# Score row of a graph layer: two four-column transposes and a trip through DRAM in place of eight broadcast transposes

## What was changed

The score column of each block is scaled by 0.8 into `si_col` by ScalarE. When four blocks are there, one transpose turns the four columns into four rows of 128 in PSUM, ScalarE copies them to SBUF, SyncE writes them to a DRAM row, waits for the write, and reads the row back on all 128 partitions into `si8`. The written orders of all engines are new. `WEIGHTS_PE`, `WEIGHTS_ACT` and `WEIGHTS_DVE` are shown, the others are reordered in the same way; only I changes in the number of its steps (two in place of eight).

```diff
-WEIGHTS_PE = ("O4 O5 T0 T1 O6 T2 J0 J1 T3 I0 O7 J2 T4 J3 T5 G0 I1 I2 I3 J4 T6 J5 G1 T7 J6 G2 I4 I5 J7 G3 I6 I7 G4 "
-              "G5 V0 G6 G7 V1 V2 V3 V4 V5 V6 V7")
-WEIGHTS_ACT = ("N0 N1 H0 H1 N2 N3 R0 R1 H2 H3 N4 N5 R2 H4 H5 R3 N6 C0 R4 H6 N7 E0 H7 R5 R6 G0 G1 R7 W0 C1 E1 E2 G2 "
-               "G3 W1 E3 W2 G4 W3 G5 G6 E4 E5 W4 W5 G7 E6 E7 W6 W7 K0 K1 K2 K3")
-WEIGHTS_DVE = ("X0 S0 X1 S1 X2 X3 S2 S3 H0 H1 X4 X5 S4 S5 X6 H2 H3 R0 S6 X7 H4 H5 S7 R1 R2 R3 R4 H6 H7 P0 R5 R6 R7 "
-               "W0 P1 P2 W1 P3 W2 W3 P4 P5 W4 W5 D0 Y0 P6 P7 W6 Y1 Y2 Y3 W7")
-WEIGHTS_POOL = "N0 N1 N2 N3 N4 N5 N6 N7 S0 S1 S2 K4 S3 K5 K6 K7 S4 S5 S6 S7 B0 B1"
-
+WEIGHTS_PE = ("O4 O5 T0 T1 O6 J0 J1 T2 T3 O7 J2 J3 T4 T5 G0 I0 J4 J5 T6 T7 G1 J6 J7 G2 I1 G3 G4 G5 G6 G7 V0 V1 V2 "
+              "V3 V4 V5 V6 V7")
+WEIGHTS_ACT = ("N0 N1 H0 H1 N2 N3 H2 H3 R0 R1 N4 N5 R2 R3 H4 H5 N6 C0 G0 N7 R4 H6 H7 R5 R6 G1 R7 C1 G2 E0 E1 G3 W0 "
+               "W1 E2 E3 E4 W2 W3 G4 E5 G5 G6 W4 W5 G7 E6 E7 W6 K0 W7 K1 K2 K3")
+WEIGHTS_DVE = ("X0 S0 X1 S1 X2 X3 S2 S3 H0 X4 H1 X5 S4 S5 X6 R0 H2 H3 S6 X7 S7 H4 H5 R1 R2 R3 H6 H7 R4 R5 R6 R7 P0 "
+               "P1 W0 W1 P2 P3 W2 W3 P4 P5 W4 W5 D0 P6 P7 W6 Y0 Y1 Y2 Y3 W7")
+WEIGHTS_POOL = "N0 N1 N2 N3 N4 N5 N6 N7 S0 S1 S2 K4 B0 K5 S3 K6 K7 S4 S5 S6 S7 B1"
...
@@ -186,6 +186,9 @@
         s0 = sb("s0", [P, 1])
         g = sb("g", [P, NB])
         sj = sb("sj", [P, NB])
+        si_col = sb("si_col", [P, NB])
+        si_rows = sb("si_rows", [BPC, 2, P])
+        si_d = nc.dram_tensor("si_row", (1, N), F32).ap()
         esj = sb("esj", [P, NB])
         den = sb("den", [P, NB])
         esi = sb("esi", [P, NB])
@@ -218,7 +221,8 @@
         ahi_done, alo_done = sem("ahi_done"), sem("alo_done")
         res_done, res_read = sem("res_done"), sem("res_read")
         den_done, rden_done, x2_done, out_done = sem("den_done"), sem("rden_done"), sem("x2_done"), sem("out_done")
-        si_done, si_read = sem("si_done"), sem("si_read")
+        sicol_done, si_done, si_read = sem("sicol_done"), sem("si_done"), sem("si_read")
+        si_written, si_loaded = sem("si_written"), [sem("si_loaded0"), sem("si_loaded1")]
         at_done, athi_done, atlo_done = sem("at_done"), sem("athi_done"), sem("atlo_done")
         esj_done, e3_done = sem("esj_done"), sem("e3_done")
         mul3_done, whi_done, wlo_done = sem("mul3_done"), sem("whi_done"), sem("wlo_done")
@@ -320,7 +324,12 @@
 
                 if more:
                     load_x(i + 1)
-                for s in range(8, 16):
+                for s in range(8, 10):
+                    freed(i, s)
+                    load_adj(i, s)
+                for c in range(2):
+                    si_row(i, c)
+                for s in range(10, 16):
                     freed(i, s)
                     load_adj(i, s)
                 if more:
@@ -329,6 +338,13 @@
                         load_adj(i + 1, s - 16)
                 for j, end in ((0, 4), (4, 8)) if more else ((0, 4), (4, 6), (6, 7), (7, 8)):
                     store(i, j, end)
+
+            def si_row(i, c):
+
+                sp.wait_ge(si_read, i * 2 + c + 1)
+                sp.dma_start(si_d[0, chunk(c)].rearrange("(j p) -> j p", p=P), si_rows[:, c]).then_inc(si_written, 16)
+                sp.wait_ge(si_written, 16 * (2 * i + c + 1))
+                sp.dma_start(si8[:, chunk(c)], si_d[:, chunk(c)].partition_broadcast(P)).then_inc(si_loaded[c], 16)
 
             def store(i, j, end):
 
@@ -505,7 +521,7 @@
                     if j >= R3_RING:
                         act.wait_ge(rlo_done, i * LNS + l * NB + j - R3_RING + 1)
                         act.wait_ge(sj_done, i * NB + j - R3_RING + 1)
-                        act.wait_ge(si_done, i * NB + j - R3_RING + 1)
+                    sc.mul(si_col[:, j:j + 1], ps[:, pj_bank(l, j), D + 1:D + 2], 0.8).then_inc(sicol_done, 1)
                     sc.copy(r3[:, j % R3_RING], ps[:, pj_bank(l, j), 0:D + 2]).then_inc(r3_done, 1)
                     sc.activation(esi[:, j:j + 1], ps[:, pj_bank(l, j), D + 1:D + 2], ACT.Exp,
                                   scale=-0.2).then_inc(esi_done, 1)
@@ -558,17 +574,17 @@
                 sc.copy(p_hi[:, t % RING], p_work[:, t % RING]).then_inc(phi_done, 1)
 
             def si_copy(i, c):
-                act.wait_ge(si_done, i * NB + (c + 1) * BPC)
-                sc.mul(si8[:, chunk(c)], ps[:, SI_BANKS[c]], 0.8).then_inc(si_read, 1)
+                act.wait_ge(si_done, i * 2 + c + 1)
+                sc.copy(si_rows[:, c], ps[0:BPC, SI_BANKS[c], 0:P]).then_inc(si_read, 1)
 
             def exp3(i, v):
                 mb, n = pair(v)
                 if v == 0:
                     act.wait_ge(res_done, i * RES + L2 + BPC)
-                    act.wait_ge(si_read, i * 2 + 1)
+                    act.wait_ge(si_loaded[0], 16 * (i + 1))
                 elif v == NV // 2:
                     act.wait_ge(res_done, i * RES + L2 + NB)
-                    act.wait_ge(si_read, i * 2 + 2)
+                    act.wait_ge(si_loaded[1], 16 * (i + 1))
                 if v < NV // 2:
                     act.wait_ge(sj_done, i * NB + mb.stop)
                     sc.activation(esj[:, mb], sj[:, mb], ACT.Exp, scale=0.2).then_inc(esj_done, 1)
@@ -1057,7 +1073,7 @@
                     elif what == "F":
                         group(i, f, j)
                     elif what == "I":
-                        si_row(i, j)
+                        si_turn(i, j)
                     elif what == "G":
                         gh(i, j)
                     elif what == "t":
@@ -1093,14 +1109,11 @@
                                  ht_hi[:, fb, chunk(c)], ht_lo[:, fb, chunk(c)], fb == 0, fb == FB - 1)
                 last.then_inc(tp_done, 1)
 
-            def si_row(i, j):
-
-                c = j // BPC
-                pe.wait_ge(r3_done, i * NB + j + 1)
-                if j % BPC == 0:
-                    pe.wait_ge(res_read, i * RES + SI_FREE[c])
-                nc.tensor.transpose(ps[:, SI_BANKS[c], blk(j % BPC)],
-                                    r3[:, j % R3_RING, D + 1:D + 2].broadcast_to([P, P]),
+            def si_turn(i, c):
+
+                pe.wait_ge(sicol_done, i * NB + BPC * (c + 1))
+                pe.wait_ge(res_read, i * RES + SI_FREE[c])
+                nc.tensor.transpose(ps[0:BPC, SI_BANKS[c], 0:P], si_col[:, BPC * c:BPC * (c + 1)],
                                     ident[:]).then_inc(si_done, 1)
 
             def gh(i, k):
```

More of the change, by code:

```diff
@@ L55 @@
             L3B: (0, 1, 2, 3, 4, 6, 0, 1)}
[L63 to L68, removed]
@@ L70 @@
-BLOCKS_PE = ("b0 b1 b2 a3 c4 d4 d5 c5 c6 d6 c7 d7 b3 f4 P0 P1 f5 f6 P2 P3 e4 e5 T0 e6 e7 f7 T1 J0 T2 P4 P5 J1 J2 "
-             "T3 P6 P7 J3 T4 F0 F1 T5 J4 F2 F3 T6 T7 J5 F4 J6 J7 F5 F6 F7")
-BLOCKS_ACT = ("N4 N5 B4 N6 B5 B6 N7 B7 A0 A1 n0 n1 H0 A2 A3 n2 H1 H2 n3 R0 H3 R1 n4 R2 n5 H4 H5 n6 R3 n7 R4 H6 H7 "
-              "R5 R6 R7")
-BLOCKS_DVE = ("x4 s4 x5 s5 x6 x7 s6 B4 s7 B5 B6 B7 A0 A1 X0 X1 S0 X2 S1 S2 X3 S3 H0 A2 A3 H1 H2 X4 R0 X5 S4 S5 H3 "
-              "R1 X6 R2 S6 X7 S7 H4 H5 R3 H6 R4 R5 H7 R6 R7")
@@ L86 @@
-WEIGHTS_POOL = "N0 N1 N2 N3 N4 N5 N6 N7 S0 S1 S2 K4 S3 K5 K6 K7 S4 S5 S6 S7 B0 B1"
-FIRST_PE = "M0 M1 b0 b1 T0 T1 c0 c1 o0 T2 +J0 T3 +J1 t0 t1 T4 T5 +J2 +S0 +S1 T6 T7 +J3 t2 t3 +S2"
-FIRST_ACT = "M0 M1 N0 N1 N2 H0 N3 H1 H2 H3 +R0 N4 N5 t0 t1 H4 N6 H5 N7 +R1 +A0 H6 H7 +R2 +E0 +R3 t2 +E1 t3"
-FIRST_DVE = ("S0 S1 S2 S3 M0 M1 C0 B0 S4 S5 G0 H0 V0 H1 S6 H2 H3 S7 +R0 t0 t1 H4 +R1 H5 H6 H7 +R2 +R3 +M0 t2 +M1 "
+FIRST_LAYER_PE = ("S0 J0 J1 S1 J2 J3 S2 S3 J4 J5 W0 W1 J6 J7 S4 S5 W2 S6 W3 W4 S7 S8 W5 S9 W6 W7 S10 S11 S12 W8 W9 S13 "
+                  "W10 S14 S15 W11 a0 W12 a1 a2 W13 W14 W15")
@@ new lines @@
+FIRST_LAYER_ACT = ("R0 A0 R1 E0 R2 R3 E1 P0 P1 E2 R4 A1 R5 P2 R6 R7 E3 E4 P3 E5 P4 A2 A3 E6 P5 E7 P6 P7 A4 E8 E9 P8 P9 "
+                   "E10 A5 A6 P10 E11 E12 P11 N0 N1 B0 E13 P12 N2 B1 B2 N3 E14 P13 P14 A7 E15 P15 B3")
+FIRST_LAYER_DVE = ("R0 R1 R2 M0 M1 R3 L0 M2 L1 R4 A0 R5 L2 A1 M3 M4 R6 L3 R7 L4 M5 A2 M6 L5 M7 L6 L7 A3 A4 M8 M9 L8 x0 "
+                   "L9 x1 s0 s1 M10 L10 M11 x2 s2 A5 x3 L11 B0 M12 s3 M13 L12 B1 B2 M14 L13 M15 L14 L15 A6 A7 B3")
+BLOCKS_PE = ("b0 b1 b2 b3 a3 d4 d5 c4 c5 d6 c6 c7 d7 f4 f5 e4 P0 P1 f6 P2 P3 e5 T0 e6 e7 f7 J0 T1 T2 P4 P5 P6 T3 "
+             "P7 J1 J2 J3 T4 T5 F0 T6 F1 J4 J5 T7 F2 F3 J6 J7 F4 F5 F6 F7")
@@ new lines @@
+BLOCKS_ACT = ("N4 N5 B4 N6 B5 B6 N7 B7 A0 A1 n0 H0 n1 A2 A3 n2 H1 H2 R0 n3 H3 R1 n4 R2 n5 n6 H4 R3 n7 H5 H6 H7 R4 "
+              "R5 R6 R7")
+BLOCKS_DVE = ("x4 s4 x5 x6 s5 s6 x7 s7 B4 B5 B6 B7 A0 A1 X0 S0 X1 S1 X2 S2 X3 S3 H0 A2 A3 X4 H1 X5 H2 S4 S5 H3 R0 "
+              "X6 X7 S6 R1 S7 R2 H4 H5 H6 R3 H7 R4 R5 R6 R7")
+WEIGHTS_PE = ("O4 O5 T0 T1 O6 J0 J1 T2 T3 O7 J2 J3 T4 T5 G0 I0 J4 J5 T6 T7 G1 J6 J7 G2 I1 G3 G4 G5 G6 G7 V0 V1 V2 "
+              "V3 V4 V5 V6 V7")
+WEIGHTS_ACT = ("N0 N1 H0 H1 N2 N3 H2 H3 R0 R1 N4 N5 R2 R3 H4 H5 N6 C0 G0 N7 R4 H6 H7 R5 R6 G1 R7 C1 G2 E0 E1 G3 W0 "
```

(17 more changed lines are left out.)

## The computation

```python
# x: (8, 1024, 256), adj: (8, 1024, 1024)
def layer3(X, A, Wv, bv, aw, ab, Wk, bk):
    Xw = X @ Wv + bv
    sj = Xw @ aw[:d, 0]
    si = Xw @ aw[d:, 0]
    e = leaky_relu(sj[:, None, :] + si[:, :, None] + ab[0], negative_slope=0.2)
    alpha_matrix = A * exp(e)
    transition = alpha_matrix / (sum(alpha_matrix, axis=-1, keepdims=True) + 1e-12)
    H, Xk = 0, X
    for k in range(3):
        H = H + Xk @ Wk[k] + bk[k]
        Xk = einsum('bij,bjd->bid', transition, Xk)
    return relu(H)
h = relu(layernorm(x))
x = x + layer3(h, adj, ...)
```

## Where the time went without the edit

| what | value |
|---|---|
| median of 3 runs | 1517.71 us (1517.66 to 1518.79) |
| profiled execution | 1517.98 us, span 1516.2 us |
| PE busy | 1504.9 us (99%), 10268 instructions |
| DVE busy | 997.8 us (66%) |
| ACT busy | 785.4 us (52%) |
| POOL busy | 409.3 us (27%) |
| granted TensorE clock | full speed in all 40 slices |
| bytes moved by DMA | 59 GB/s mean |

### One profiled run, no edit

How to read it: one execution, slowest core, us unless ns; L and a number is a source line. 1 busy time by engine, 2 the same in 40 slices (tenths; PEclk the granted TensorE clock), 3 DMA queues, 4 the chain that set the end, 5 groups by cost and what they waited for, 6 DMA issues and landing times.

```text
span 1516.2 us, 27375 instructions
## 1 busy us (share of the span) xinstructions
PE 1504.9 (99%) x10268; PEld 1393.1 (92%) x10268; DVE 997.8 (66%) x2316; ACT 785.4 (52%) x1651; POOL 409.3 (27%) x892
## 2 busy tenths in 40 slices
PE   7999999999999999999999999999999999999999
PEld 6989999899998999989998899988999899998999
DVE  5855758567684676746767476674766648666484
ACT  4634736346464564636546365453745537445381
POOL 6332131322313223222322224122240222502221
PEclk9999999999999999999999999999999999999999
DMA  4210312103121031110212012220112301221021
GB/s 139 84 56 1 112 34 79 56 9 104 43 70 57 15 98 57 57 55 25 88 56 82 31 43 71 70 97 2 56 57 70 98 1 59 68 71 57 1 76 37
DMA packets 54978, 88.79 MB, mean 59 GB/s; under 512 B 3392, under 2 KB 21440, under 8 KB 54848
## 3 DMA queue, kind: packets, MB, share of 16 engines
q1 hardware_dynamic: 54432, 86.79, 17.5%
q10 hardware_dynamic: 416, 0.26, 0.1%
HBM read 78.65 MB, written 8.39 MB: 57 GB/s over the span
## 4 chain that ended last, share of the span: by engine, by line
PE 99%; DMA 0%; DVE 0%; ACT 0%; issue 0%; ACTq 0%; POOL 0%
PE ps L899 32%; PE ps L901 32%; PE ps L900 32%; PE ps L917 3%; PE ps L1102 0%; DMA bq_raw<-bq_dram 0%; PE ps L874 0%; PE ps L887 0%; DVE ht_lo L657 0%; PE ps L895 0%; DVE t_lo L802 0%; ACT t_hi L535 0%; DVE u L751 0%; ACTq L469 0%; DVE x L754 0%
## 5 line engine op out<-in xcount | busy, mean ns | idle before, releaser
L899 PE MATMUL ps<-r_hi,a_hi 128*128 128x258 f32 (+1 forms) x1536 | 437.7, 285 | 0.0
L900 PE MATMUL ps<-r_lo,a_hi 128*128 128x256 f32 x1536 | 432.5, 282 | 0.0
L901 PE MATMUL ps<-r_hi,a_lo 128*128 128x258 f32 (+1 forms) x1536 | 432.4, 282 | 0.0
L374 POOL TENSOR_SCALAR ve<-mv 128x1 f32<-128x1 f32 x248 | 52.0, 210 | 992.5 <-DVE mv L653 983.6
L900 PEld LDWEIGHTS ps<-r_lo,a_hi 128*128 128x128 f32 x1536 | 290.7, 189 | 1.8
L899 PEld LDWEIGHTS ps<-r_hi,a_hi 128*128 128x128 f32 x1536 | 289.5, 188 | 2.2
L901 PEld LDWEIGHTS ps<-r_hi,a_lo 128*128 128x128 f32 x1536 | 290.4, 189 | 0.0
L482 ACT ACTIVATE h<-x,nmr,rstd 128x256 f32<-128x256 f32 x192 | 116.1, 609 | 198.5 <-POOL nmr L378 198.5
L657 DVE TENSOR_TENSOR ht_lo<-ps,ht_hi 128x256 fp32r<-128x256 f32 x192 | 77.3, 419 | 143.0 <-ACT ht_hi L487 141.4
L899 PE MATMUL ps<-r_hi,p_hi 128*128 128x258 f32 x512 | 144.6, 282 | 0.0
L376 POOL TENSOR_TENSOR rstd<-ve,minus_half 128x1 f32<-128x1 f32 x248 | 138.9, 560 | 20.7
(11 more groups left out here) (131 smaller groups left out, 3581.9 us busy)
## 6 DMA issues: line engine op xcount, KB each, us to landing
adj_in<-adjT_dram SPq DMA_DIRECT2D x128, 512.0 KB, 3.7
out_dram<-x SPq DMA_DIRECT2D x15, 512.0 KB, 2.9
x_in<-x_dram SPq DMA_DIRECT2D x7, 1024.0 KB, 5.7
x_in<-x_dram SPq DMA_DIRECT2D x4, 256.0 KB, 5.0
w_raw<-w_dram SPq DMA_DIRECT2D x1, 512.0 KB, 7.4
wk_raw<-wk_dram SPq DMA_DIRECT2D x1, 512.0 KB, 7.8
bk_raw<-bk_dram SPq DMA_DIRECT2D x1, 384.0 KB, 8.3
wk_raw<-wk_dram ACTq DMA_DIRECT2D x1, 256.0 KB, 3.8
```

Of the source, the lines that this page charges most:

```text
L374: gp.tensor_scalar(ve[:, j:j + 1], mv[:, j, 1:2], LN_EPS, 1.0, ALU.add, ALU.mult).then_inc(ve_done, 1)
L899: mm(out, a_hi_, b_hi, start=first, stop=False)
L900: mm(out[:, 0:b_lo.shape[-1]], a_hi_, b_lo, start=False, stop=False)
L901: return mm(out, a_lo_, b_hi, start=False, stop=last)
```

## Timing with the edit

Run time stayed within half a per cent, down by 0.19%.

| | before | after |
|---|---|---|
| median | 1517.84 us (1517.29 to 1519.0, 14 runs) | 1515.14 us (1513.46 to 1516.4, 14 runs) |
| ratio | | 0.9981, 95% interval 0.9974 to 0.9988 |
| span of the profiled execution | 1516.2 us | 1513.8 us |

What follows compares the result with a forecast made beforehand. The prediction took TensorE to bound the kernel: 48 fewer transposes at 0.11 us save 5.3 us, giving 1512.4 us; with 0.2 us allowed for uncovered waits it forecast 1512.6 us, range 1511.2 to 1515.4.

Steps and rivals of the forecast that it cites:

- TensorE bounds, so transposes taken out pay: Whole kernel: chain is 99% PE, so the change pays by TensorE time removed and loses by new waits before TensorE.
- A transpose costs 0.11 us, whether its weights are 128 copies of one column or four columns: On TensorE: three transposes step in 0.33 us, 0.11 us each; the four-column ones are priced the same.
- The weights stage gains 5.3 us: On TensorE: two transposes replace eight per graph, 48 fewer over 8 graphs, at 0.11 us each 5.3 us.
- ScalarE works under 1 us more per graph: On ScalarE: two 0.60 us scalings go, eight one-column ones at 0.18 us and two small copies come; under 1 us more.
- The round trip through DRAM is hidden by what ScalarE does in between: Between row half 0 and its exponential: seven us or so of other ScalarE work hides the transfers; second half alike.
- the 7.4 us taken as its bound: Score row's way through DRAM: two transfers, each at most an adjacency load's 3.7 us, take up to 7.4 us.
- The forecast of a slower kernel: Before each weighted aggregation: exposed round trip, exponential about 2 us late, TensorE waits; about 1528 us; slower by over 0.2%: 0.07.
- The new orders cost 0.2 us in all: Projection stage: a shorter TensorE queue between transpose and projection could uncover waits; 0.2 us allowed over eight graphs.
- those under 0.2%: Whole kernel: the case of a time within 0.2% of the kernel before, chance 0.11; faster by over 0.2% had 0.82.

## Afterwards

### Why the time fell by half of what was forecast

The main cause of the outcome is this: six fewer transposes per graph brought about 5 us, and the new instruction orders of the stages in front of the score row, which came in the same change, took about 1.9 us of it back. With the new score row and its two stages kept and the front orders (first steps, first layer, blocks) put back, the kernel took 1512.86 us, 4.60 us under the kernel before, where the full change is 2.70 under it. With the front orders alone in the kernel before, it took 1519.36 us, 1.90 us over it (0.6 to 3.3 by its interval).

**TensorE bounds, so transposes taken out pay.** Right. TensorE is 99% of the chain before and after.

**A transpose costs 0.11 us, whether its weights are 128 copies of one column or four columns.** Right, and the record's 0.27 us would have been the wrong price. A turn in the changed kernel steps by 0.11 us, and with each turn done four times (48 transposes more) the kernel took 5.37 us longer, 0.112 us each. The Trainium skill, "TensorE: Matmul & The Clock Gate", Part 4, gives about 275 ns for a transpose in a kernel and puts most of it down to access latency; the records here agree with 0.27 us, and 48 times the page's figure would have been 13.2 us (an estimate), which no run shows.

**The weights stage gains 5.3 us.** Right: the eight stages that hold the projections, the score row and the weighted aggregation of the fourth layer became 5.29 us shorter on TensorE together. That is two things. Undisturbed, a stage fell from 53.77 to 53.01 us, 0.76, of which six transposes are 0.66 (with the transposes brought back to eight by repeating them, an undisturbed stage took 53.65); and about 0.8 us in all came back in some graphs, where the weighted aggregation waited for its low half. The exponentials start later than before (154.07 against 148.40 us in graph 0, of which 1.3 us is the later start of the whole stage), so the adjacency blocks that their products free are loaded later, and VectorE waited 21 times for one, 10.4 us in all, against 4 times and 1.8 us before. Most of that TensorE never felt.

**ScalarE works under 1 us more per graph.** It held, but the working behind it was off, without harm to the sum. It took eight one-column scalings at the 0.18 us that a record of one lasts, yet ScalarE's busy time fell from 785.4 to 784.4 us. Records overlap on ScalarE too: a scaling lasts 0.14 us from 148.30 in graph 0, and the next copy starts at 148.35. A record was taken for a step here, which had been avoided for the transposes.

**The round trip through DRAM is hidden by what ScalarE does in between.** Right as forecast, 4.3 us with 2.3 us to spare for the first half in graph 0, and at least 1.4 us to spare in each of the sixteen trips; the 7.4 us taken as its bound was well above it. But it is hidden by the new order alone. The same route in the old orders took 1555.95 us, 38 us over the kernel before: ScalarE stood 2.4 us per graph for the row, and VectorE 39.4 us in all for adjacency blocks, whose loads stood behind the row's second half in SyncE's order. The forecast of a slower kernel had named the first of these (1528 us) and not the second.

**The new orders cost 0.2 us in all. This is the step that failed.** It looked for stalls only in the projection stage, where the score row stood, and passed over the reordered stages in front of it. There the orders cost about 1.9 us by the two measurements above. One part is the blocks stage (the plain aggregation layer), 0.15 us in each graph, 1.2 us in all: three products in a row use two PSUM banks, and the third waits for VectorE to leave the first. The trace names no such wait, but the third product's matmuls start 0.14 us late, just behind the end of VectorE's addition. The other is the first layer of graph 0: from its fourth score product to the blocks stage TensorE took 47.8 us in all five profiles with the old orders and 48.3, 48.6 and 48.8 us in the three with the new, so 0.5 to 1.0 us. Together that is 1.7 to 2.2 us. The further 0.7 us by which the changed kernel's profile was longer up to that product cannot be put down to the orders, as executions with one and the same order differ there by 1 us and more. A part of the loss that the trace names is a wait for p_lo, 0.55 us here, 0.6 and 0.2 us in the other two profiles with the new orders and none in the five with the old:

```profile
37.20 0.28 PE L917 MATMUL ps<-r_hi,p_lo 128*128 128x258 f32 x1
38.03 0.39 PE L915 MATMUL ps<-r_hi,p_hi 128*128 128x258 f32 x1 [0.55 <-DVE p_lo L786]
```

The forecast time of 1512.6 us was 2.5 us under the measured 1515.14. It is the time of the kernel whose front orders are old (1512.86 us): what was forecast was the mechanism, not the whole diff. The measured time lies 0.3 us inside the end of the forecast range (1515.4 us), and that is luck, as no term of the sum stood for the front orders; the gain of 0.18% fell among those under 0.2%, which had a chance of 0.11.

### What to carry to other kernels

Price a diff stage by stage, the stages included that only change their order: here orders far from the mechanism took back about 1.9 of its 5 us. Do not cut a set of orders at a seam where work of both sides is in flight; where the new orders of the weights stage met the old one of the last stage, or the old the new, the last stage alone grew by 6 and by 26 us, and the tests cut there answered nothing. Look for small losses in the steps between starts, not in the busy share: the Trainium skill, "Perfetto Trace Analysis", warns in its opening note that matmul busy time is a bad metric because matmuls are pipelined, and the traces agree: TensorE did 5.3 us less work in transposes, its idle time stayed at 11.3 and 11.2 us, and the time that the orders lost counts as busy. Price short instructions by the step to the next start and not by their record, on ScalarE as on TensorE. A transfer put into an in-order queue delays all that stands behind its wait, so ask of each new DMA what it is in front of.

### What was not expected of the hardware

A transpose with four columns as weights loads them in 0.08 us where 128 columns take 0.13, but the kernel gains nothing of it: both step by 0.11 us. The two views by source line, of the kernel before and after:

```profile
L1102 PEld LDWEIGHTS ps<-ident,r x64: 134/135/137, 139.3 to 1461.5; 128*128 128x128 f32 x64
```

```profile
L1116 PEld LDWEIGHTS ps<-ident,si_col x16: 82/83/83, 146.6 to 1457.6; 128*4 128x4 f32 x16
```

A 2 KB row was written to DRAM and its landing seen within 1.2 us of the issue (147.44 to 148.64); so it was in fifteen of the sixteen writes, and one took 2.3 us. The Trainium skill, "DMA: Bandwidth & Descriptors", in the anatomy of one DMA on the GpSimd path, has a fixed cost of about 2.0 us for a transfer on that path; these writes, issued by SyncE, were shorter but for the one, so that figure does not carry over to them.

In the first 22 us matmuls take longer steps. In the changed kernel's timeline of PE 258-column matmuls step by 0.21 us where they later take 0.12:

```profile
19.23 0.42 PE L915 MATMUL ps<-wv_hi,ht_hi 128*128 128x258 f32 x1
19.44 0.42 PE L916 MATMUL ps<-wv_lo,ht_hi 128*128 128x258 f32 x1
```

In the kernel before the last such step began at 18.58 us. The later end belongs to the execution and not to the orders: with the new score row in otherwise old orders, 512-column matmuls still stepped by 0.42 and 0.43 us from 20.49 us on, and from 21.34 on by 0.25 and 0.23:

```profile
20.49 0.63 PE L915 MATMUL ps<-ht_hi,wm_hi 128*128 128x512 f32 x1
20.91 0.60 PE L916 MATMUL ps<-ht_lo,wm_hi 128*128 128x512 f32 x1
21.34 0.41 PE L917 MATMUL ps<-ht_hi,wm_lo 128*128 128x512 f32 x1
```

The granted clock that the profile records reads 1.00 over 10 to 20 us in both the kernel before and the changed one. In the kernel with the front orders alone it reads 0.50 over 16 to 18 us, the lower of its two levels (1.2 GHz), and there the 258-column matmuls have the same steps of 0.21 to 0.22 us. So the slow steps look like the lower level of the clock, and the record of some executions does not have it; that is a reading from the equal steps and was not tried further.
